# V of the halos in four column groups, and the ends of the strips of probabilities handled together

### Which function is being tuned?

```python
# x: [8192, 2048] f32; 32 heads of 64; WINDOW = 8
h = layernorm(x)
q, k, v = split_heads(h @ qkv_w.T)
attn = (q @ k.T) * 64 ** -0.5
m = local_mask(8, n)        # (8 - |i-j|/2)/8 for i-8 <= j < i+8, else 0
attn = softmax(where(m != 0, attn * m, -inf))
x = x + layernorm((attn @ v) @ proj_w.T + proj_b)
# ffn: h2 = layernorm(x) * ln_weight + ln_bias
out = (h2 @ sign(weight).T) * max(abs(weight)) * gamma + beta
x = x + layernorm(out)
```

### What does the change do?

V of the last 16 tokens is no longer a ninth tile of each column block. Two items, one for blocks 0 and 1 and one for 2 and 3, compute it in 32 matmuls each: output partitions 0 to 15 and 64 to 79 hold the sums of the first block over the first and the second half of the contraction, 32 to 47 and 96 to 111 those of the second block. ScalarE copies the upper two to SBUF, VectorE adds the two halves. A new tensor Vt holds, for each pair of heads and each pair of query blocks, the 16 rows of V that a window reaches beyond its 128, for each head and block on 16 partitions of their own and in that head's 64 columns, with zeros elsewhere. GpSimd fills it from V in 56 small copies; VectorE clears it at the start.

In a step, the last 16 columns of the four strips are written side by side (32 columns apart), so that one transpose turns all four, and one matmul of 64 columns with Vt adds their part to the output of the whole step. Transposes of a step go from eight to five, value matmuls from four to three. ScalarE's one copy of the transposed strips becomes three, GpSimd's one product two. The ring of tstrip goes from four steps to three, that of pstrip from four to two. The masks are kept once, not twice, and read with a broadcast. The clears of KTz and pstrip move from the start into the V stage.

```diff
 TOK = OWN + 2 * HALO
 KWIN = 144
 KG = 347
-SW = NT * 2 * KWIN
+SW = NT * KWIN
+PSTEP = 5 * 128
 NEG = -1.0e30
 EPS = 1e-5
 SEQ = 8192
 NB = 512
 HALFW = 8 * NB
 FULLW = 16 * NB
-VROW = 9 * 128
+VROW = 8 * 128
+V_ITEMS = ([(0, vt) for vt in range(8)] + [(0, 8)] + [(1, vt) for vt in range(8)]
+           + [(2, vt) for vt in range(8)] + [(2, 8)] + [(3, vt) for vt in range(8)])
 STEPS = 64
 LAG_S = 3
 LAG_T = LAG_S + 3
...
     ybuf = place("ybuf", 2 * D, F32, at_wp + 40960)
     attnT3 = attnT[:].rearrange("p (k c) -> p k c", c=OWN)
     lnT3 = lnT[:].rearrange("p (k c) -> p k c", c=TOK)
-    VTOK4 = VTOK[:].rearrange("p (h t c) -> p h t c", t=9, c=128)
+    VTOK4 = VTOK[:].rearrange("p (h t c) -> p h t c", t=8, c=128)
+    Vt4 = Vt[:].rearrange("p (h s c) -> p h s c", s=4, c=128)
 
 
     banks = [nc.alloc_psum_tensor(f"bank{i}", [128, NB], F32) for i in range(8)]
...
         parts = [(0, 0, 8), (64, 8 + OWN, 8)] if u == 0 else [(0, 8 + 128 * (u - 1), 128)]
         return [(lnT3[:, half * 8:(half + 1) * 8, do:do + wd], src[:, :, so:so + wd]) for so, do, wd in parts]
 
-    def v_rows(vt):
-        return 128 if vt < 8 else 2 * HALO
-
     def v_evac(n):
-        ng, vt = divmod(n, 9)
-        return (VTOK4[0:v_rows(vt), 4 * ng:4 * ng + 4, vt, :],
-                vbanks[n % 4][0:v_rows(vt), :].rearrange("p (h c) -> p h c", c=128))
+        ng, vt = V_ITEMS[n]
+        return (VTOK4[:, 4 * ng:4 * ng + 4, vt, :], vbanks[n % 4][:].rearrange("p (h c) -> p h c", c=128))
+
+    def v_end(ng, b, h2):
+
+        p0 = 32 * (2 * (b % 2) + h2)
+        return Vt4[p0:p0 + 16, 4 * ng:4 * ng + 4, b // 2, 64 * h2:64 * h2 + 64]
+
+    def v_by_dve(n):
+
+        return V_ITEMS[n][1] == 8 or n % 2 == 0
+
+    def v_evacuated(n):
+
+        count = len([i for i in range(n + 1) if v_by_dve(i) == v_by_dve(n)])
+        return (v_evv if v_by_dve(n) else v_evs), count
 
 
 
...
         return KTz[:, (ph % 2) * 2 * TOK:(ph % 2 + 1) * 2 * TOK].rearrange("p (h c) -> p h c", c=TOK)
 
     def ts(g):
-        return tstrip[:, (g % 4) * 4 * KWIN:(g % 4 + 1) * 4 * KWIN]
+        return tstrip[:, (g % 3) * 4 * KWIN:(g % 3 + 1) * 4 * KWIN]
 
     def ts3(g):
         return ts(g).rearrange("p (u c) -> p u c", c=KWIN)
 
     def pu(g):
-        return pstrip[:, (g % 4) * 1024:(g % 4 + 1) * 1024].rearrange("p (u c) -> p u c", c=256)
+        return pstrip[:, (g % 2) * PSTEP:(g % 2) * PSTEP + 512].rearrange("p (u c) -> p u c", c=128)
+
+    def p_ends(g):
+
+        return pstrip[:, (g % 2) * PSTEP + 512:(g % 2 + 1) * PSTEP]
 
     def pt(g):
-        return ptbuf[:, (g % 2) * 4 * KWIN:(g % 2 + 1) * 4 * KWIN].rearrange("p (u c) -> p u c", c=KWIN)
+        return ptbuf[:, (g % 2) * 512:(g % 2 + 1) * 512]
+
+    def pt_end(g, i):
+
+        return ptail[64 * i:64 * i + 64, (g % 2) * 64 + 32 * i:(g % 2) * 64 + 32 * i + 32].rearrange(
+            "p (h c) -> p h c", c=16)
+
+    def window(mask_, g, i):
+        b = 2 * (g % 4) + i
+        return mask_[:, b * KWIN:(b + 1) * KWIN][:, None, :].broadcast_to([128, 2, KWIN])
 
     def neg_max(g):
         return soft[:, (g % 4) * 12:(g % 4) * 12 + 4]
...
             for u in range(3, 9):
                 load_x(u)
             load_v(2, 1, 0, FULLW)
-            g_.wait_ge(tile_mm, 9)
-            load_v(3, 2, 0, FULLW)
-            load_strip(0)
-            load_strip(1)
-            g_.wait_ge(tile_mm, 18)
-            load_v(4, 3, 0, FULLW)
-            load_strip(2)
-            load_strip(3)
-            load_proj(0)
-            load_proj(1)
+            g_.wait_ge(vt_clear, 1)
+            for n in range(len(V_ITEMS)):
+                if n == 9:
+                    g_.wait_ge(tile_mm, 9)
+                    load_v(3, 2, 0, FULLW)
+                    load_strip(0)
+                    load_strip(1)
+                if n == 17:
+                    g_.wait_ge(tile_mm, 17)
+                    load_v(4, 3, 0, FULLW)
+                    load_strip(2)
+                    load_strip(3)
+                    load_proj(0)
+                    load_proj(1)
+                ng, vt = V_ITEMS[n]
+                if 1 <= vt < 8:
+                    g_.wait_ge(*v_evacuated(n))
+                    for h2 in range(2):
+                        g_.tensor_copy(v_end(ng, vt - 1, h2), VTOK4[0:16, 4 * ng:4 * ng + 4, vt, 64 * h2:64 * h2 + 64]
+                                       ).then_inc(vt_made, 1)
             g_.wait_ge(mask_in[1], 16)
             for G in range(STEPS + LAG_T):
                 g, r_ = G - LAG_S, G - LAG_S - 2
...
                     g_.dma_start(out=lnb[:], in_=lnwb_bc[1]).then_inc(lnp_in[1], 16)
                 if step(r_):
                     g_.wait_ge(recip, r_ + 1)
-                    if r_ >= 4:
-                        g_.wait_ge(p_tr, r_ - 3)
-                    g_.tensor_mul(pu(r_)[:, :, 0:KWIN], ts3(r_),
-                                  rtotal(r_)[:, :, None].broadcast_to([128, 4, KWIN])).then_inc(normed, 1)
+                    if r_ >= 2:
+                        g_.wait_ge(p_tr, r_ - 1)
+                    g_.tensor_mul(p_ends(r_).rearrange("p (u c) -> p u c", c=32)[:, :, 0:16], ts3(r_)[:, :, 128:KWIN],
+                                  rtotal(r_)[:, :, None].broadcast_to([128, 4, 16]))
+                    g_.tensor_mul(pu(r_), ts3(r_)[:, :, 0:128],
+                                  rtotal(r_)[:, :, None].broadcast_to([128, 4, 128])).then_inc(normed, 1)
                 if step(g):
                     bias(g, 0)
                     bias(g, 1)
...
                                            ls(u)[:, kc * 128:(kc + 1) * 128], ident[:])
                     last.then_inc(half_tx, 1)
 
+            def v_bank_free(n):
+                if n >= 4:
+                    t.wait_ge(*v_evacuated(n - 4))
+
             def v_tile(n, k0, k1):
-                ng, vt = divmod(n, 9)
-                rows = v_rows(vt)
+                ng, vt = V_ITEMS[n]
                 if k0 == 0:
                     if vt == 0:
                         t.wait_ge(vw_in[0 if ng == 0 else ng + 1], 16)
                     t.wait_ge(tx_v, min(vt + 1, 8) + 1)
                     t.wait_ge(tx_s, min(vt + 1, 8) + 1)
-                    if n >= 4:
-                        t.wait_ge(v_evv if n % 2 == 0 else v_evs, (n - 4) // 2 + 1)
+                    v_bank_free(n)
                 elif n == 0:
                     t.wait_ge(vw_in[1], 16)
                 for kc in range(k0, k1):
-                    last = t.matmul(vbanks[n % 4][0:rows, :],
-                                    lnT[:, kc * TOK + 128 * vt:kc * TOK + 128 * vt + rows],
+                    last = t.matmul(vbanks[n % 4][:], lnT[:, kc * TOK + 128 * vt:kc * TOK + 128 * vt + 128],
                                     vwbf[:, (ng % 2) * FULLW + kc * NB:(ng % 2) * FULLW + (kc + 1) * NB],
                                     start=(kc == 0), stop=(kc == 15))
                 if k1 == 16:
                     last.then_inc(tile_mm, 1)
+
+            def v_halos(n):
+
+                ng = V_ITEMS[n][0]
+                t.wait_ge(vw_in[ng + 2], 16)
+                t.wait_ge(tx_v, 9)
+                t.wait_ge(tx_s, 9)
+                v_bank_free(n)
+                for k8 in range(8):
+                    for q in range(4):
+                        kc = q // 2 * 8 + k8
+                        last = t.matmul(vbanks[n % 4][32 * q:32 * q + 2 * HALO, :],
+                                        lnT[:, kc * TOK + OWN:kc * TOK + OWN + 2 * HALO],
+                                        vwbf[:, (q % 2) * FULLW + kc * NB:(q % 2) * FULLW + (kc + 1) * NB],
+                                        start=(k8 == 0), stop=(k8 == 7))
+                last.then_inc(tile_mm, 1)
 
             def qk(n0, n1):
                 for n in range(n0, n1):
...
                 if g:
                     t.wait_ge(p_ev, g)
                 for u in range(4):
-                    t.transpose(tbank[:, u * 256:u * 256 + 128], pu(g)[:, u, 0:128], ident[:])
-                    last = t.transpose(tbank[:, u * 256 + 128:u * 256 + 256], pu(g)[:, u, 128:256], rolled[:])
+                    t.transpose(tbank[:, u * 128:u * 128 + 128], pu(g)[:, u, :], ident[:])
+                last = t.transpose(tbank[:, 512:640], p_ends(g), rolled[:])
                 last.then_inc(p_tr, 1)
 
             def values(g):
...
                     t.wait_ge(o_evv, g)
                     t.wait_ge(o_evs, g)
                 for i in range(2):
-                    b = 2 * (g % 4) + i
-                    o = obank[:, i * 256:i * 256 + 256]
-                    t.matmul(o, VTOK4[:, ph, b, :], pt(g)[:, 2 * i:2 * i + 2, 0:128], start=True, stop=False)
-                    last = t.matmul(o.rearrange("p (h c) -> p h c", c=128)[:, :, 112:128], VTOK4[:, ph, b + 1, :],
-                                    pt(g)[:, 2 * i:2 * i + 2, 128:KWIN], start=False, stop=True)
+                    t.matmul(obank[:, i * 256:i * 256 + 256], VTOK4[:, ph, 2 * (g % 4) + i, :],
```

(103 more changed lines are left out.)

### What did one profiled run look like?

One profiled execution on the slowest core, in us unless ns is written; L12 is line 12 of the kernel. 1 busy time (PEld: TensorE's weight loads), 2 busy tenths in 40 slices (PEclk: granted clock), 3 DMA queues, 4 the chain that ended last, 5 costly groups with the idle time before them and its releaser, 6 DMA issues.

```text
span 710.7 us, 13294 instructions; the slowest of 8 cores (707.4 to 710.7 us)
## 1 busy us (share of the span) xinstructions
PE 657.1 (92%) x4048; PEld 355.1 (50%) x4048; DVE 425.3 (60%) x798; ACT 331.4 (47%) x888; POOL 205.5 (29%) x271
## 2 busy tenths in 40 slices
PE   0599999999999999999999999899999999879992
PEld 0344444444666666666666666544444544434441
DVE  7795101011567777777777777521588848787764
ACT  0223000001467777777777777712343324545343
POOL 2000000000566666666666665700000100000000
PEclk9999999999999999999999999999999999999997
DMA  8994939940335565555555653792546495735453
GB/s 195 285 226 129 190 59 156 173 86 1 60 61 97 116 117 124 117 120 120 121 117 119 119 121 92 118 177 92 141 114 190 140 276 177 236 107 190 133 191 149
DMA packets 18101, 98.66 MB, mean 139 GB/s; under 512 B 2274, under 2 KB 2274, under 8 KB 11490
## 3 DMA queue, kind: packets, MB, share of 16 engines
q0 software_dynamic: 10656, 67.11, 44.1%
q1 hardware_dynamic: 7378, 30.71, 15.0%
HBM read 114.59 MB, written 16.78 MB: 185 GB/s over the span
## 4 chain that ended last, share of the span: by engine, by line
PE 73%; DVE 10%; issue 9%; DMA 3%; ACT 3%; POOL 1%; DVEq 0%; ACTq 0%; SPq 0%; POOLq 0%
PE bank L535 31%; PE bank L598 18%; PE bank L511 15%; DVE bnst L799 3%; PE bank L551 2%; PE bank L559 2%; PE bank L560 2%; PE bank L572 2%; DMA bet<-bias_bc 2%; DVE ymid L945 1%; DMA y_scratch<-abuf 1%; ACT junk L788 1%; DMA fwstage<-ffn_wt 1%; ACT tstrip L725 1%; PE bank L658 1%
## 5 line engine op out<-in xcount | busy, mean ns | idle before, releaser
L535 PE MATMUL bank<-lnT,wbf 128*128 128x512 bf16 (+2 forms) x1280 | 248.4, 338 | 0.0
L535 PEld LDWEIGHTS bank<-lnT,wbf 128*128 128x128 bf16 x1280 | 122.7, 98 | 83.8 <-issue 0.4
L424 POOL TENSOR_TENSOR tstrip<-tstrip,maskb 128x288 f32<-128x288 f32 x128 | 93.5, 731 | 158.5 <-DVE tstrip L822 158.5
L511 PE MATMUL bank<-vwbf,lnT 128*128 128x512 bf16 (+1 forms) x576 | 128.8, 382 | 5.2 <-ACT lnT L667 5.2
L725 ACT ACTIVATE tstrip<-tstrip,soft 128x144 f32<-128x144 f32 x256 | 103.5, 405 | 44.4 <-DVE soft L881 44.1
L598 PE MATMUL bank<-Wf,attnT 128*128 128x512 fp8e4 x512 | 114.5, 387 | 0.0
L598 PE MATMUL bank<-Wp,attnT 128*128 128x512 bf16 x512 | 113.3, 379 | 0.5 <-DVE attnT L876 0.5
L822 DVE TENSOR_TENSOR tstrip<-bank,maskm 128x288 f32<-128x288 f32 x128 | 58.0, 453 | 64.1 <-PE bank L551 63.9
L511 PEld LDWEIGHTS bank<-vwbf,lnT 128*128 128x128 bf16 (+1 forms) x576 | 54.9, 97 | 75.4 <-issue 12.4
L598 PEld LDWEIGHTS bank<-Wf,attnT 128*128 128x128 bf16 x512 | 50.9, 100 | 61.8 <-issue 4.2
L598 PEld LDWEIGHTS bank<-Wp,attnT 128*128 128x128 bf16 x512 | 49.6, 98 | 58.1 <-issue 1.0
(11 more groups left out here) (101 smaller groups left out, 694.4 us busy)
## 6 DMA issues: line engine op xcount, KB each, us to landing
fwstage<-ffn_wt SPq DMA_DIRECT2D x32, 512.0 KB, 5.4
wbf<-qk_strips POOLq DMA_DIRECT2D x32, 512.0 KB, 6.7
xbuf<-x_shard POOLq DMA_DIRECT2D x8, 1024.0 KB, 13.6
Wp<-proj_wt POOLq DMA_DIRECT2D x4, 2048.0 KB, 33.0
xre<-x_shard POOLq DMA_DIRECT2D x8, 1024.0 KB, 9.2
y_scratch<-abuf POOLq DMA_DIRECT2D x8, 1024.0 KB, 6.5
ybuf<-y_scratch SPq DMA_DIRECT2D x8, 1024.0 KB, 8.6
out<-fbuf POOLq DMA_DIRECT2D x7, 1024.0 KB, 10.6
```

What stands on the lines that cost most here:

```text
L424: g_.tensor_add(ts(g)[:, i * QUERIES:(i + 1) * QUERIES], ts(g)[:, i * QUERIES:(i + 1) * QUERIES], maskb[:, b * QUERIES:(b + 1) * QUERIES]) ...
L511: last = t.matmul(vbanks[n % 4][0:rows, :], lnT[:, kc * TOK + 128 * vt:kc * TOK + 128 * vt + rows], vwbf[:, (ng % 2) * FULLW + kc * NB:(ng ...
L535: last = t.matmul(qkbanks[gg % 3][:, 0:wd], wslot(2 * ph + is_k)[:, kc * 128:(kc + 1) * 128], lnT[:, kc * TOK + c0:kc * TOK + c0 + wd], st ...
```

### How long did it take before?

| what | before |
|---|---|
| median of 3 runs | 713.51 us |
| the profiled execution's own time | 712.51 us |
| its span, slowest core (others from 707.4) | 710.7 us |
| TensorE busy | 657.1 us (92%) |
| VectorE busy | 425.3 us (60%) |
| ScalarE busy | 331.4 us (47%) |
| GpSimd busy | 205.5 us (29%) |
| granted TensorE clock, mean of a core | 0.99 |
| share of TensorE in the chain that ended last | 73% |

### Faster or slower?

Run time went down by 2.7%.

The kernel after takes 693.8 us (median of 4 runs, 693.35 to 694.52) against 713.33 us before (4 runs, 712.29 to 714.14): a ratio of 0.9728, 95% interval 0.9711 to 0.9745, so 19.5 us less. The forecast was 693.5 us.

A forecast was written before the change was run, and what follows sets the result against it. TensorE was taken as the limit where the change acts, in the V and attention stages. Sum: 713.5 - 9.5 (halos) - 1.5 (clears) - 10.6 (transposes) + 1.5 (stalls) = 693.4, say 693.5 us; 8 in 10 between 688 and 703.

The forecast's parts named there:

- V of the halos: V stage: 64 matmuls of 16 stationary columns, put into four column groups side by side, fall from 14.5 to 5 us, gain 9.5.
- Attention: Attention steps: five transposes instead of eight save 0.165 us in each of 64 steps, 10.6 us.
- merging the two short value matmuls: Attention step: two short matmuls become one of as many columns, worth almost nothing.
- ScalarE and the rings: Attention: ScalarE's two small copies add about 0.3 us net a step, TensorE stays the limit; halved strip buffers keep slack.
- 1.5 us for stalls: Attention: an allowance of 1.5 us added to the time for stalls.
- The start: Before the first V matmul: VectorE's clears ahead of the normalization shrink from 8.8 to 6.9 us, gain 1.5 us.

### Why was the prediction right?

The forecast was 693.5 us (688 to 703), and 693.8 us was measured. The main cause is that TensorE, the limit of both stages that the change touches, was rid of 10.7 us of halo matmuls and of 10.9 us of attention work.

**V of the halos.** The forecast took four column groups to run side by side, 5 us for the 64 matmuls that took 14.5 us in one group, a gain of 9.5 us. They took 3.8 us, a gain of 10.7: 3.8 times as fast with four groups, and close to the 3.6 us that the forecast had worked out before it added some for loss. The trace counts twelve of them within 0.2 us, where a group alone shows three. With the two loops exchanged, so that a group's eight matmuls are issued in a row, it never counts more than six, the same 64 took 9.0 us and the kernel 700.6 us. So the gain is overlap of column groups, and it lives on the order of issue. The Trainium skill, in "TensorE: Matmul & The Clock Gate", section "Measured speedup vs the span model", gives 2.38 times for three column tiles of 32 columns. No run here had three; four gave 3.8, each group at full depth of the contraction and with 16 of its 32 columns in use.

**Attention.** The forecast had three transposes of 0.055 us less in each of 64 steps, 10.6 us, and nothing for merging the two short value matmuls. The stage from the first to the last Q and K matmul lost 10.9 us on every core, 279.8 to 268.9. With three transposes put back it took 278.6 us: they are worth 9.7 us, or 0.051 us each in this place, and the rest, the merged matmul as far as the timeline of a step shows it, 1.2 us. The term was right in sum, a little large for the transposes and too small for the values. That it reached the end shows that no other engine set the step.

**ScalarE and the rings.** The forecast said that ScalarE, busy for 78 us in 100 and near 90 with two more copies a step, would leave TensorE the limit, and kept 1.5 us for stalls. It came to 83: over 240 us of the stage ScalarE was busy for 198.3 us after and 180.7 before, which is about 0.2 us more a step and not the 0.3 of the forecast (an estimate from these two and from steps of 4.20 and 4.37 us). The stage had no stall: with the small copies made twice, ScalarE at 218 us of 240, five of eight cores still took 268.9 us, and the other three lost 1.7 us to a stretch at half clock. Halving the strip buffers cost nothing visible in this stage.

**The start.** This term was wrong. The forecast gave 1.5 us for shorter clears on VectorE ahead of the normalization. The statistics of the halo rows began at 14.12 us before, the moment that the clears and two small copies ended, and at 13.1 to 14.8 us after, now behind the transfer of those rows; the median core gained 0.3 us. With VectorE's 6.9 us clear moved to GpSimd they began at 13.0 to 13.7 us and the kernel took 693.62 us, the same. The forecast looked at the length of the clears and not at what else the first statistics wait for; in the trace before, the transfer ended unseen under the clears.

**What it left out.** TensorE stands 2.0 us before attention for the last of 56 small copies of V's end rows (GpSimd, 0.39 us each, two per tile, behind the tile's copy out of PSUM). Moving only that wait behind the first six steps gave 690.94 us, and 92.0 instead of 94.2 us in the V stage of every core.

**The sum.** That the forecast came within 0.3 us of the measured time is in part luck. Of its gain of 20.1 us, on the two slowest cores profiled, the V stage gave 1.0 less (10.7 us of matmuls less the wait of 2.2, against 9.5), the start 0.7 less and the part behind the attention stage lost 1.4; against that stand 0.3 more from attention and the 1.5 us that were kept for stalls and not needed. That makes 18.8 of the 18.9 us between these two cores' spans; the median times differ by 19.5.

**The end.** Behind a stop of 1.6 us for GpSimd's division in the last steps, four of the eight cores after show a granted clock of 0.73 to 0.84 from 430 to 438 us; before, all eight show 1.00 behind the same stop (1.54 us). The slowest core of the kernel after (the granted clock is the third number from the end; a core without the fall has 1.00 there):

```profile
430.00:434.00 4.00, 2.40 (x11) 1.14 (x12) 1.47 (x4) 2.63 (x12) 4.00 (x8) 0.76 1.09 205
```

From the last Q and K matmul to the first of the feed-forward layer the four took 124.5 us, the other four 123.3 to 123.4, and before it was 123.4 on six cores and 123.7 and 124.0 on two. So the fall costs 1.1 to 1.2 us, and without it this part did not change. Between the slowest core before and the slowest after this part differs by 0.6 of the 1.4 us. The feed-forward layer's matmuls took 1.5 more, 128.6 against 127.1 us, and what follows 0.6 less (each rounded). The slowest core's trace shows 10.2 us at half clock in that layer, before 6.8; but another core after took 127.1 us with 10.2 as well, so the cause of this part is not shown. Whether the change brings on the fall behind the stop stays open too: it came on three cores with the column groups in turn, two with the wait moved, three with the clear on GpSimd, six with the small copies doubled (behind a stop of 1.2 us), and on none with three transposes put back.

### What carries over to other kernels?

Matmuls with few stationary columns (16 here) can share TensorE if their outputs lie 32 partitions apart, and the groups must alternate in the order of issue: 3.8 us with one of each group in turn, 9.0 us with each group's run in a row, 14.5 us in one group. Where one engine is busy without a gap, count what leaves it and multiply by the steps; then look at every place where a new producer (here small GpSimd copies) is waited for ahead of a stage, and put that wait at the first use. Before you book a gain for work ahead of a start, ask what else the start waits for: it may end just under the work that you take away.

### What did the runs show that was not expected?

Behind a stop of 2 us TensorE can lose nearly as much again in clock. In the run with the small copies doubled, three of eight cores show this behind the same 2.0 us wait before attention (windows of one core: busy us, count, granted clock, then DMA share and GB/s):

```profile
157.00:158.00 1.00, 1.00 (x6) 1.00 0.00 0
158.00:159.00 1.00, 1.00 (x4) 0.59 0.00 0
159.00:160.00 1.00, 1.00 (x4) 0.50 0.00 0
160.00:161.00 1.00, 1.00 (x4) 0.50 0.00 0
161.00:162.00 1.00, 1.00 (x4) 0.70 0.00 0
```

On this core TensorE had not stood for as long as 1 us since 60 us, stood for 2.0 us, ran 1.3 us more at 2.4 GHz and then about 3.4 us at 1.2 GHz. Those three cores took 270.6 us for the stage and the others 268.9, so 1.7 us. With the column groups in turn it was four cores. On these seven the fall came at once or up to 1.3 us after the restart. The kernel after, the one with three transposes put back and the one with the clear on GpSimd have the same stop and show no fall on any core. Nor does any core of the two kernels without the stop, the one before and the one with the wait moved. So the fall was seen only behind the stop, on 7 of 40 cores; what decides which of them it strikes, the traces don't say.

Matmuls of different column groups do not start strictly in the order of issue: with eight of one group in a row, the second group's first started 6 ns after the first group's fifth, ahead of three that had been issued before it, and the third and fourth group did the same.
